# Expert stage: four places for first-layer weights, two for second-layer weights, copied separately

### Which function is being tuned?

```python
x = x + gnn(layernorm(x), W_self, W_neigh, b, src, dst)
x = x + ffn(layernorm(x), gate_w, gate_b, w1, b1, w2, b2, gamma, beta)

def ffn(x, ...):                      # 16 experts, 2 per node, hidden width 512
    topk_vals, topk_idx = top_k(x @ gate_w + gate_b, 2)
    topk_w = softmax(topk_vals)
    h = relu(x @ w1[e] + b1[e])       # for the chosen experts e
    expert_out = h @ w2[e] + b2[e]
    y = x + sum(topk_w * expert_out)
    return layernorm(y) * gamma + beta
```

### What does the change do?

`load_w` becomes `load_w1` (bias and first-layer weights) and `load_w2` (second-layer weights). First-layer weights and biases get four places instead of two, second-layer weights two instead of four; the space in all is the same. In step n VectorE now does `load_w1` of n+3, `load_w2` of n+1 and `split` of n+2; each of the two loads reads the item's number for itself.

```diff
-        b1e = part(2 * FC).rearrange("p (s c) -> p s c", c=FC)
+        b1e = part(4 * FC).rearrange("p (s c) -> p s c", c=FC)
...
-        w1e = agg_w[:, 0:4 * KC * F].rearrange("p (s a k f) -> p s a k f", s=2, a=2, k=KC)
-        w2e = agg_w[:, 4 * KC * F:2 * WPLACE].rearrange("p (s a c d) -> p s a c d", s=4, a=2, c=FC)
+        w1e = agg_w[:, 0:8 * KC * F].rearrange("p (s a k f) -> p s a k f", s=4, a=2, k=KC)
+        w2e = agg_w[:, 8 * KC * F:2 * WPLACE].rearrange("p (s a c d) -> p s a c d", s=2, a=2, c=FC)
...
-            def load_w(s, m):
+            def load_w1(s, m):
 
                 n = 4 * m + s
                 e = dve.value_load(items[0:1, bass.ds(n, 1)], min_val=0, max_val=NEXP - 1)
-                dve.wait_ge(l1_done, n + 1)
-                dve.wait_ge(relu_done, n + 1)
-                v.tensor_copy(b1e[:, s % 2, :], b1T[:, bass.ds(e * FC, FC)])
-                v.tensor_copy(w1e[:, s % 2, :, :, :].rearrange("p a k f -> p (a k f)"),
+                if not (isinstance(m, int) and m == 0):
+                    dve.wait_ge(l1_done, n - 1)
+                    dve.wait_ge(relu_done, n - 1)
+                v.tensor_copy(b1e[:, s, :], b1T[:, bass.ds(e * FC, FC)])
+                v.tensor_copy(w1e[:, s, :, :, :].rearrange("p a k f -> p (a k f)"),
                               W1[:, bass.ds(e, 1), :, :, :].rearrange("p e a k f -> p (e a k f)")).then_inc(w1_copied, 1)
-                if not (isinstance(m, int) and m == 0):
-                    dve.wait_ge(l2_done, 4 * (m - 1) + s + 3)
-                v.tensor_copy(w2e[:, s, :, :, :].rearrange("p a c d -> p (a c d)"),
+
+            def load_w2(s, m):
+
+                n = 4 * m + s
+                e = dve.value_load(items[0:1, bass.ds(n, 1)], min_val=0, max_val=NEXP - 1)
+                dve.wait_ge(l2_done, n + 1)
+                v.tensor_copy(w2e[:, s % 2, :, :, :].rearrange("p a c d -> p (a c d)"),
                               W2[:, bass.ds(e, 1), :, :, :].rearrange("p e a c d -> p (e a c d)")).then_inc(w2_copied, 1)
...
-                for job, ahead in ((load_w, 3), (split, 2)):
+                for job, ahead in ((load_w1, 3), (load_w2, 1), (split, 2)):
                     run_item(job, n, ahead, m)
```

More of the change, by code:

```diff
@@ L230, in build @@
         yo = part(4 * D).rearrange("p (s d) -> p s d", d=D)
-        WPLACE = 2 * KC * F + 4 * FC * D
+        WPLACE = 4 * KC * F + 2 * FC * D
         agg_w = agg_f[:, AFTER_GT:AFTER_GT + WPLACE].bitcast(f16)
-        w1e = agg_w[:, 0:4 * KC * F].rearrange("p (s a k f) -> p s a k f", s=2, a=2, k=KC)
-        w2e = agg_w[:, 4 * KC * F:2 * WPLACE].rearrange("p (s a c d) -> p s a c d", s=4, a=2, c=FC)
+        w1e = agg_w[:, 0:8 * KC * F].rearrange("p (s a k f) -> p s a k f", s=4, a=2, k=KC)
+        w2e = agg_w[:, 8 * KC * F:2 * WPLACE].rearrange("p (s a c d) -> p s a c d", s=2, a=2, c=FC)
         at[0] = 0
-        part(4 * D + 4 * P + 2 * FC + 2 * F + 2 * F + 4 * D)
+        part(4 * D + 4 * P + 4 * FC + 2 * F + 2 * F + 4 * D)
         XB_EARLY = part(TAIL_AT[2] * D).rearrange("p (b d) -> p b d", d=D)
@@ L761, in relu @@
                     ins = a.activation(hr[:, s % 2, c * P:(c + 1) * P], p_h[s % 2][:, c * P:(c + 1) * P], ACT.Relu,
-                                       bias=b1e[:, s % 2, c:c + 1], scale=1.0 / WS1)
+                                       bias=b1e[:, s, c:c + 1], scale=1.0 / WS1)
                 ins.then_inc(relu_done, 1)
@@ L955, in up @@
                     for y, (wa, xa, k) in enumerate(terms):
-                        ins = t.matmul(p_h[s % 2][:, c * P:(c + 1) * P], w1e[:, s % 2, wa, k, c * P:(c + 1) * P],
+                        ins = t.matmul(p_h[s % 2][:, c * P:(c + 1) * P], w1e[:, s, wa, k, c * P:(c + 1) * P],
                                        xT[:, s % 2, xa, k, :], start=(y == 0), stop=(y == len(terms) - 1))
@@ L967, in down @@
                 for y, (h, wa, c) in enumerate(terms):
-                    ins = t.matmul(p_y[s % 2], h[:, s % 2, c * P:(c + 1) * P], w2e[:, s, wa, c, :],
+                    ins = t.matmul(p_y[s % 2], h[:, s % 2, c * P:(c + 1) * P], w2e[:, s % 2, wa, c, :],
                                    start=(y == 0), stop=(y == len(terms) - 1))
```

### What does the profiler show before the change?

One profiled execution on the slowest core, in us unless ns is written; L12 is line 12 of the kernel. 1 busy time (PEld: TensorE's weight loads), 2 busy tenths in 40 slices (PEclk: granted clock), 3 DMA queues, 4 the chain that ended last, 5 costly groups with the idle time before them and its releaser, 6 DMA issues.

```text
span 930.1 us, 15516 instructions
## 1 busy us (share of the span) xinstructions
PE 534.0 (57%) x4348; PEld 428.1 (46%) x4348; DVE 559.6 (60%) x1472; ACT 296.6 (32%) x699; POOL 606.3 (65%) x590
## 2 busy tenths in 40 slices
PE   0024456544555665455555565534699999999610
PEld 0012244333343444344444444324599998998500
DVE  8813355566655566645544544578477777776494
ACT  2701121111122121100110010010388888887521
POOL 2067777777777777777777777306667877765012
PEclk9999777677766677777666667755999999999855
DMA  7444555656555555444444444310332222223986
GB/s 182 137 130 147 154 170 163 190 168 187 175 167 174 169 169 170 150 125 126 127 129 124 125 129 130 88 45 1 77 93 85 85 85 86 75 74 93 214 151 84
DMA packets 64921, 119.77 MB, mean 129 GB/s; under 512 B 11567, under 2 KB 39391, under 8 KB 64892
## 3 DMA queue, kind: packets, MB, share of 16 engines
q0 software_dynamic: 29472, 72.56, 27.8%
q1 hardware_dynamic: 35272, 46.48, 17.7%
q10 hardware_dynamic: 148, 0.43, 0.2%
HBM read 100.21 MB, written 21.19 MB: 131 GB/s over the span
## 4 chain that ended last, share of the span: by engine, by line
POOL 48%; issue 19%; PE 15%; DVE 10%; DMA 5%; ACT 1%; POOLq 0%; ACTq 0%; SPq 0%; DVEq 0%
POOL arena L592 43%; PE PS L956 6%; PE PS L968 6%; POOL arena L620 2%; DMA arena<-h_tab,arena 2%; DMA arena<-xh_tab,tok_of 1%; PE PS L933 1%; PE PS L944 1%; DVE arena L1384 1%; DVE W L1080 1%; DVE W L1380 1%; DMA W<-in_dst 1%; DVE W L1375 1%; DMA W<-z_tab 1%; DVE W L1368 1%
## 5 line engine op out<-in xcount | busy, mean ns | idle before, releaser
L592 POOL DMA_INDIRECT arena<-h_tab,arena x416 | 416.9, 1002 | 161.3 <-issue 160.0
L836 PE MATMUL PS<-arena 128*128 128x257 f16 x416 | 142.6, 358 | 252.2 <-DMA arena<-h_tab,arena 252.2
L836 PEld LDWEIGHTS PS<-arena 128*128 128x128 f16 x416 | 51.2, 123 | 290.3 <-issue 202.6
L837 PE MATMUL PS<-arena 128*128 128x256 f16 x416 | 145.5, 365 | 0.0
L1153 DVE TENSOR_TENSOR AGG<-AGG,PS 128x384 f32 x52 | 28.9, 555 | 125.5 <-PE PS L843 118.3
L1112 DVE TENSOR_TENSOR arena<-iota,arena 128x512 f16<-128x512 f16 x104 | 70.4, 690 | 53.2 <-PE PS L837 43.7
L956 PE MATMUL PS<-arena,AGG 128*128 128x128 f16 x1536 | 97.4, 221 | 2.1 <-DVE AGG L1329 2.0
L626 POOL DMA_INDIRECT z_tab<-arena,meta_of x64 | 76.1, 1189 | 33.7 <-issue 16.9
L968 PE MATMUL PS<-AGG,arena 128*128 128x256 f16 x768 | 95.7, 273 | 0.2 <-DVE arena L1340 0.2
L707 ACT ACTIVATE arena<-PS 128x257 f32<-128x257 f32 x52 | 19.8, 381 | 236.5 <-PE PS L837 236.5
L956 PEld LDWEIGHTS PS<-arena,AGG 128*128 128x128 f16 x1536 | 88.6, 98 | 5.3 <-DVE AGG L1329 2.0
(11 more groups left out here) (197 smaller groups left out, 946.8 us busy)
## 6 DMA issues: line engine op xcount, KB each, us to landing
W<-in_L_ffn_w SPq DMA_DIRECT2D x31, 512.0 KB, 4.1
arena<-h_tab,arena POOLq DMA_INDIRECT x416, 2.8
W<-z_tab SPq DMA_DIRECT2D x3, 1344.0 KB
arena<-h_tab SPq DMA_DIRECT2D x25, 125.0 KB
arena<-in_x SPq DMA_DIRECT2D x25, 125.0 KB
out<-arena SPq DMA_DIRECT2D x25, 125.0 KB
xh_tab<-arena SPq DMA_DIRECT2D x25, 125.0 KB
out<-W POOLq DMA_DIRECT2D x3, 672.0 KB, 6.9
```

Of the source, the lines that this page charges most:

```text
L592: g.indirect_dma_start(msg[:, s, u, 0:2 * D], None, h_tab[:, :], bass.IndirectOffsetOnAxis(ap=srcT[:, t:t + 1], axis=0)).then_inc(gathered ...
L836: t.matmul(p, oh[:, h, u, :], msg[:, s, u, D:2 * D + 1], start=first, stop=False)
L837: return t.matmul(p[:, 0:D], oh[:, h, u, :], msg[:, s, u, 0:D], start=False, stop=last)
```

### What were the times without the change?

| | before |
|---|---|
| median of 3 runs | 932.29 us |
| the profiled execution's own time | 932.27 us |
| its span in the trace | 930.1 us |
| busy over the span: TensorE, VectorE, ScalarE, GpSimd | 57%, 60%, 32%, 65% |
| busy in 720 to 780 us: TensorE, VectorE, ScalarE, GpSimd | 59.27, 45.54, 51.87, 47.50 us of 60 |
| granted TensorE clock in 720 to 780 us | 1.00 |

### Did it help?

Slower: a run takes 0.68% more time than it did.

The changed kernel takes 940.54 us (median of 15 runs, 933.89 to 945.13) against 933.75 us for the kernel before (15 runs, 931.56 to 936.44). The ratio is 1.0068 with a 95% interval of 1.0050 to 1.0087: slower by 6.3 us, between 4.7 and 8.1.

A forecast was written before the change was run, and what follows sets the result against it. The prediction took TensorE to set the expert stage's pace, with VectorE's loop close behind. Its sum was 932.3 + 2.5 + 1.0 + 1.2 = 937.0 us, range 932.0 to 943.0.

The forecast's parts named there:

- The late residual loads: End of the expert stage: loads go out 4.6 us later and run into the loads of the expert outputs, 1.2 us.
- The last second layer: End of the expert stage: its weight copy, now behind the last split, delays it by reading plus copy (0.30 + 0.70), 1.0 us.
- The stage: Expert stage: VectorE's second number reading (0.30 us) nearly fills its 0.35 us slack; with jitter 0.04 us an item, 2.5 us over 64.
- the prediction's own counter-case: VectorE reads the number while the copy before still runs; the stage keeps its pace, about 1 us remains at the end: 933.3 us.
- TensorE sets the pace: Expert stage, 720 to 780 us: TensorE busy 59.27 of 60 us, 3.02 us an item, little idle to remove.
- the prediction's VectorE loop: Expert stage, per item: split, number reading, bias copy, first-layer copy, then TensorE's first layer 0.24 us later; the change keeps it.

### Why the prediction came out as it did

It forecast 937.0 us, slower, in a range of 932.0 to 943.0; the kernel took 940.54 us. The direction and the range were right, in part by luck: the largest term had the right size for a wrong reason, and another was far too small. 1.5 us of the 3.5 us between is the base: over more runs the kernel before took 933.75 us, not the 932.3 the sum began with. The largest part of the slowdown lies in one of the two smaller terms of its sum, at the end of the stage.

**The late residual loads (forecast 1.2 us): the place was right, the size was not, nor the way.** These loads bring the last residual rows over the space of the weights and wait for the last second-layer copy. The main cause of the slower kernel is that this copy now comes after VectorE's last split, so that the loads go out 0.03 us ahead of the last second layer instead of 3.73. GpSimd's last scatter then landed 7.67 us after its issue instead of 4.19, and the loads of the expert outputs wait for it: from the last second layer to the first addition on these outputs it took 16.97 us instead of 14.12. With the loads released early again the changed kernel took 936.03 us, 0.23% over before instead of 0.68%: 4.2 of the 6.3 us. With only these loads put late in the kernel before it took 0.31% (2.9 us) longer, and its last scatter 7.00 us. The prediction had the loads run into those of the expert outputs, at a cost of 1.2 us; in fact the two never overlapped. In all four of these kernels the last scatter, which carries next to nothing, landed only when the residual transfers had ended (their last packets end within 0.05 us of each other), and the loads of the expert outputs started 10.2 to 11.5 us after the release of the residual loads. So the later release was mostly passed on to the end, 2.85 us of 3.70. The Trainium skill, "DMA: Bandwidth & Descriptors", section "Queues, rings and completion order", says that each DMA engine takes turns among the queues that have work, a packet at a time. No run here shows how these turns fell; why a scatter of so few bytes ended only with the 1.92 MB of the other queue stays open.

**The last second layer (forecast 1.0 us): right, 0.7 us.** Its copy stands behind the last split, and it began 5.10 us after the last first layer instead of 4.38. The copy itself took its 0.69 us; of the 0.30 us forecast for reading the item's number 0.07 showed.

**The stage (forecast 2.5 us): the size right by luck, the mechanism wrong.** From the third to the last first layer it grew from 183.01 to 185.26 us. But VectorE's second reading of the item's number does not fill its slack, as the prediction argued: it mostly shows as 0.07 us between the copies, because most of it runs while the copy before it does, as the prediction's own counter-case had said. VectorE went on waiting 0.39 us an item for ScalarE. The stage lost its pace all the same, through GpSimd, which the prediction did not look at: gather, scatter and two pauses took 1.13 + 1.18 + 0.61 = 2.92 us of a period of 3.00 before the change, and 3.05 of 3.04 with it. With the gathers left out from the fifth item on, and the second reading still there, the stage of the changed kernel fell to 178.56 us, 2.93 us an item. So the period of the changed kernel is GpSimd's.

**TensorE sets the pace (premise): not quite.** It was busy 59.27 of 60 us, but its own sum per item is about 2.90 us, the spacing of items in which nothing held it in both traces (as from 855.81 to 858.71 us in the changed kernel), and the 0.1 us above that was already waiting: before the change mostly for first-layer copies (21 of the 24 items that came late began within 0.27 us of their copy's end), so that the prediction's VectorE loop was real there; with the change mostly for gathers (19 of 25 late items began later than that). A busy share of 99% hid this.

What stays open is why GpSimd's gather and scatter together became 0.12 us longer. A second reading alone in the kernel before brought the stage to 184.35 us, 1.3 us of the 2.25, but no longer kernel (934.17 against 934.18 us). It moves the two copies about 0.15 us apart, and GpSimd's and VectorE's durations answer each other: without gathers the first copy fell from 762 to 696 ns, and with second-layer copies cut short the scatter fell from 1251 to 1074 ns. The Trainium skill, "SBUF — State Buffer", section "Who interferes with whom", says that VectorE in its two-port modes, which copies can enter, and GpSimd share a pair of ports, and that whichever issues first holds it for its whole instruction while the other is blocked. The trace of the changed kernel has longer instructions on both sides: a copy of 0.69 us took up to 0.97, a gather of 0.97 and a scatter of 1.02 up to 1.8. That they wait for this port, and that the new order of the copies is bad for GpSimd through it, was argued, not shown.

### What carries over to other kernels?

When a semaphore is moved to a later event, look for everything else that waits on it: a load that shared the signal of these copies, and needed only half of what the signal says, cost 2.9 and 4.2 us of 6.3 in the two tests of it. A bulk load must not be released just ahead of a small transfer that the next phase waits for: here the small one landed only with the end of the bulk. And for a stage near its limit, sum the work and the issue pauses of every engine against the period: the busiest in the profile need not be the one without slack.

### What did the hardware show that was not expected?

A read of an item's number into a register on VectorE, which stands as 0.22 to 0.33 us in most items (up to 0.8) behind a split, mostly shows as 0.07 us behind a 0.7 us copy. The last scatter landed 4.2 and 3.4 us after its issue where the residual loads had gone out 6.7 and 8.0 us ahead of it, and 7.0 and 7.7 us where they had gone out 3.1 and 2.8 us ahead: the two add up to 10.1 to 11.4 us each time, for the scatter ended with the residual transfers. And the pauses of GpSimd between two of its DMA issues were 0.30 to 0.31 us, in the changed kernel all 99 from 690 to 840 us.
